# An audio tower on one core: every engine loop of the program written out as straight code

## The chip, the cores and the metric

The kernel runs on one core of one Trainium2 chip. The metric is the device time of one launch in microseconds, from inputs in HBM to outputs in HBM. Times of several launches are given as a median; the profile is of one launch.

## The reference

64 sequences of 256 samples with 128 features go through three layers. With the sizes filled in:

```python
# tokenizer: 31 overlapping patches of 16 samples (stride 8) a sequence, 2048 numbers each
h = layernorm(einsum('bnk,dk->bnd', patches, W) + b) * gamma + beta      # (64, 31, 192)

# state-space layer on z = layernorm(h), with a residual
zx = (layernorm(z) * ln_w + ln_b) @ W_in            # 192 -> 902: gate 384, x 384, B 64, C 64, dt 6
xBC = silu(causal_conv_of_4_taps(zx[x, B, C]) + conv_b)
dt = softplus(zx[dt] + dt_bias); decay = exp(-dt * exp(A_log))
for t in range(31):                                 # scan over the patches, 6 heads of 64
    state = state * decay[t] + (dt[t] * x[t])[..., None] * B[t]
    y[t] = state @ C[t] + D * x[t]
h = h + (rmsnorm(y * silu(gate)) * rms_w) @ W_out + z

# expert layer: one of three experts a sequence
n = layernorm(h)
score = softmax(mean(n, axis=1) @ Wg.T); e = argmax(score)
out = h + (gelu(n @ W1[e] + b1[e]) @ W2[e] + b2[e]) * score[e]           # 192 -> 768 -> 192
```

## The kernel before

A tile is 4 sequences of 31 patches, 124 rows. Matrix products keep their accuracy by splitting float32 operands into a high and a low part (names that end in `h` and `l`), so that one product becomes three matmuls.

**Stage one** does the tokenizer and the state-space layer. 16 tiles are worked in 8 groups of two. It is a software pipeline: `body(g)` on each engine embeds group g (`embed`), normalizes and projects group g-1 (`turn_norms`, `project`, `convolve`), mixes group g-2 (`prepare`, `blend`, `gating_y`) and finishes group g-3 (`mixed_rows`, `average`), with g from 0 to 10. The six products of the experts' weights are loaded and split in the same iterations. Rows of the result go to a scratch tensor `hid` in HBM.

**Stage two** sorts sequences by expert into 18 tiles of 4 sequences. `at(s, par)` on each engine works on several tiles at once, `par` being the parity of s, which names the buffer. On POOL `at(s)` copies the indices of tile s+3 to `idg` (L423), passes one small instruction that only keeps two others apart (`apart`, L689), gathers that tile's rows from `hid` by an indirect DMA (L426), then copies the indices of tile s-2 to `ids` (L433), again `apart`, and scatters that tile's result to the output (L437). DVE normalizes the gathered rows (`bb`, L567), copies them (`resid`, L569), ends tile s-2 in `fin` (three instructions at L550 to L553, ahead of them a load of the tile's expert number from memory into a register, `value_load`, L547) and makes the low part `hTl` of the hidden layer of tile s-1 (L577). PE transposes (L623, L656), multiplies by W1 (L613) and by W2 (L636, L643). ACT copies and does the GELU.

Engines meet by counting semaphores: each producer adds one, each consumer waits for a count that follows from g or s. PE's first work of a group's mixing waits for POOL's `deceye` (L907) and is L1473.

Order is set by hand: each engine's instructions stand in the program as the Python code emits them. Two helpers drive it, and they emit some iterations as they stand and the middle ones as a loop of the engine:

```python
for g in range(first):                 # bodies: written out
    body(g)
with eng.Fori(first, end) as g:        # a loop of the engine: g is a register
    body(g)
for g in range(end, last + 1):         # written out
    body(g)
```

In `bodies` the loop covers g = 3 to 6 on SP, POOL and ACT and g = 4 to 6 on DVE and PE. In `tiles` it covers s = 4 to 13, two to an iteration, on PE, DVE, ACT and POOL; s up to 3 and from 14 on are written out. In a loop the counts that are waited for and the places in memory that depend on g or s are held in registers, and register instructions on the engine's sequencer make them.

Of the kernel before, what the change touches and what calls it, by code (L numbers as in the profile page):

```python
# [67 lines left out]
def audio_tower(nc, x, tok_W, tok_b, tok_gamma, tok_beta, ln_w, ln_b, W_in, conv_w, conv_b, dt_bias,  # L68
# [9 lines left out]
    NG = NSEQ // (2 * SB)  # L78
# [13 lines left out]
    NT = NSEQ // SB + NE - 1  # L92
# [12 lines left out]
    with ctx:  # L105
# [279 lines left out]
            eng.wait_ge(t_mean, NG)  # L385
            eng.wait_ge(v_mean, NG)

        def tiles(eng, at, first):

            for s in range(first, 4):  # L390
                at(s, s % 2)
            with eng.Fori(0, (NT - 8) // 2) as m:
                at(2 * m + 4, 0)
                at(2 * m + 5, 1)
            for s in range(NT - 4, NT + 2):
                at(s, s % 2)

        def tile(i):
# [2 lines left out]
        def left_by(i, per=1):  # L401

            return per * (i - 1)
# [5 lines left out]
        def stage_two_pool(pool):  # L409
# [29 lines left out]
                        in_=res[:, p, :], in_offset=None,  # L439
                        bounds_check=NTOK - 1, oob_is_err=False).then_inc(c_s[p], 16)  # L440

            tiles(pool, at, -3)

        def stage_two_act(act):
            ac = nc.scalar
            averages_done(act)
            act.wait_ge(v_r, VR_LOGIT)

            ac.activation(score_exp[:, :], neg_logit[:, :], ACT.Exp, bias=neg_max[:, :], scale=-1.0,
                          accum_out=exp_sum[:, :]).then_inc(a_r, 1)  # L450
            stage_one_done(act)

            def at(s, par):
                def gelu(f):
                    act.wait_ge(t_up, 2 * s + f + 1)
                    need(act, t_h, left_by(s, 2))
                    ac.activation(hg[:, par, f * FH:(f + 1) * FH], eU[f][0:T, 0:FH], ACT.Gelu)\  # L457
                      .then_inc(a_gelu, 1)

                if tile(s + 1):  # L460
                    i, p = s + 1, (par + 1) % 2
                    act.wait_ge(t_b, i + 1)
                    need(act, t_up, left_by(i, 2))
                    ac.activation(bTh[0:DH, p, :], eB[0:DH, 0:2 * T], ACT.Copy).then_inc(a_b, 1)
                if tile(s):
                    gelu(0)
                if tile(s - 1):
                    i, p = s - 1, (par + 1) % 2
                    for f in range(2):
                        act.wait_ge(t_h, 2 * i + f + 1)  # L470
                        need(act, t_dn, left_by(i))
                        ac.activation(hTh[:, p, f * HT:(f + 1) * HT], eH[f][:, 0:HT], ACT.Copy)\  # L472
                          .then_inc(a_hh, 1)
                if tile(s):
                    gelu(1)

            tiles(act, at, -1)

        def stage_two_dve(dve):
            ve = nc.vector  # L480
# [97 lines left out]
                                         hTh[:, p, f * HT:(f + 1) * HT].bitcast(F32), ALU.subtract)\  # L578
                          .then_inc(v_hl, 1)

            tiles(dve, at, -2)

        def stage_two_pe(pe):
            te = nc.tensor
# [74 lines left out]
                if tile(s):  # L659
                    up(1, e)  # L660

            tiles(pe, at, -1)

        block = ctx.enter_context(nc.Block())

# [4 lines left out]
            eng.wait_ge(v_wi, 1)  # L670
            eng.wait_ge(v_wo, NC + 1)

        def bodies(eng, body, first, end, last):

            for g in range(first):
                body(g)
            with eng.Fori(first, end) as g:
                body(g)
            for g in range(end, last + 1):
                body(g)  # L680

        def at_index(ap, k):
# [18 lines left out]
        def _(sp):  # L701
# [63 lines left out]
                    need(sp, p_w1, 2 * (g - 1))  # L765
                    load_experts(g - 1)

            bodies(sp, body, 3, NG - 1, NG + 2)
            stage_one_done(sp)
            sp.dma_start(b2c[:, :], b2.rearrange("e d -> (e d)").partition_broadcast(T)).then_inc(c_b2, 16)  # L770

# [5 lines left out]
        def _(pool):  # L777
# [79 lines left out]
            def body(g):  # L857
# [46 lines left out]
                if live(g - 1):  # L904
# [2 lines left out]
                    st.did(gp.tensor_tensor(deceye[:, :, :],  # L907
                                            eye[:, :].unsqueeze(1).broadcast_to((T, 2 * H, NP)),
                                            dec[:, :].unsqueeze(2).broadcast_to((T, 2 * H, NP)), ALU.mult))
            bodies(pool, body, 3, NG - 1, NG + 2)  # L910
            stage_two_pool(pool)

        @block.scalar
        def _(act):
# [115 lines left out]
            act.wait_ge(v_alog, 1)  # L1031
            ac.activation(expa[:, :], alogc[:, :], ACT.Exp).then_inc(a_expa, 1)
            raw_weights_read(act)
            bodies(act, body, 3, NG - 1, NG + 1)
            stage_two_act(act)

        @block.vector
        def _(dve):
# [317 lines left out]
            dve.wait_ge(a_expa, 1)  # L1357
            ve.tensor_scalar(rate[:, :], expa[:, :], 1.0 / RATE_UNIT, None, ALU.mult).then_inc(v_wo, 1)
            raw_weights_read(dve)
            bodies(dve, body, 4, NG - 1, NG + 2)  # L1360
            stage_two_dve(dve)

        @block.tensor
        def _(pe):
# [202 lines left out]

            turn_x(0, 0, 0)
            turn_x(1, 1, 0)  # L1570
            bodies(pe, body, 4, NG - 1, NG + 2)
            stage_two_pe(pe)

# [26 lines left out]
```

## Time and profile before

| what | value |
|---|---|
| median of 3 launches | 417.58 us (417.3, 418.44, 417.58) |
| profiled launch, first to last instruction (its span) | 415.57 us |
| profiled launch, its own time with what lies around the span | not recorded apart; the median stands 2.01 us above the span |
| PE busy (matmul) | 334.2 us, 80% of the span |
| DVE busy | 260.9 us, 63% |
| POOL busy | 192.6 us, 46% |
| ACT busy | 173.1 us, 42% |
| mean granted clock of TensorE | 0.849 of full |

### The profile page before, as it was taken

Reading aid. Unit: us, or ns where it says so; the run is one execution under the profiler, and the core shown is the slowest. Engines: PE = TensorE matmul, PEld = TensorE weight load, DVE = VectorE, ACT = ScalarE, POOL = GpSimd, SP = SyncE. Lnnn points to the kernel's source line nnn. Section 1 sums busy time; section 2 is a strip of 40 time slices with the busy share of each in tenths; the row PEclk is TensorE's granted clock in tenths of the full one; section 3 lists DMA queues with packets and bytes.
Section 4 is the critical chain, followed back from the end, with each engine's and each line's share of the span. In section 5 each row is a group of like instructions: output and inputs, shape, how many; then the busy total and the mean of one; then the engine's idle time right before and its main releaser. Section 6 shows DMA issues by size and latency. Waiting matters only on the chain.

```text
span 415.6 us, 8178 instructions
## 1 busy us (share of the span) xinstructions
PE 334.2 (80%) x2236; PEld 313.9 (76%) x2237; DVE 260.9 (63%) x776; ACT 173.1 (42%) x373; POOL 192.6 (46%) x353
## 2 busy tenths in 40 slices
PE   3829879969979969969979979963308999899991
PEld 3829769959969959959969959953208988888981
DVE  0634678877977977977976877162514655566542
ACT  1611575644653653654553736210004444344430
POOL 2005354554654653663663481131055466666543
PEclk9968998978979979979969955556557999999998
DMA  8633050050050050040020000000011111111100
GB/s 227 150 103 101 3 164 3 6 160 1 25 159 5 24 158 4 21 158 4 20 58 7 20 4 24 0 9 11 18 46 29 30 38 35 34 31 30 26 16 22
DMA packets 16617, 20.62 MB, mean 50 GB/s; under 512 B 7047, under 2 KB 12821, under 8 KB 16397
## 3 DMA queue, kind: packets, MB, share of 16 engines
q1 hardware_dynamic: 12556, 17.15, 13.9%
q0 software_dynamic: 4032, 3.12, 3.2%
q8 instruction: 14, 0.23, 0.2%
q14 instruction: 15, 0.11, 0.1%
HBM read 16.83 MB, written 3.25 MB: 48 GB/s over the span
## 4 chain that ended last, share of the span: by engine, by line
PE 39%; DVE 17%; issue 14%; POOL 12%; DMA 9%; SPq 5%; ACT 2%; POOLq 1%; DVEq 1%; ACTq 0%
PE bank L1403 8%; DMA hid<-hrow 5%; DVE acc L1245 5%; PE bank L613 4%; PE bank L1401 3%; PE bank L1455 3%; PE bank L643 3%; PE bank L1473 3%; PE bank L1494 2%; POOL rows L426 2%; SPq L716 2%; DMA rows<-hid,idg 2%; PE bank L1480 2%; PE bank L1430 2%; POOL rs L833 2%
## 5 line engine op out<-in xcount | busy, mean ns | idle before, releaser
L1403 PE MATMUL bank<-WT,xTh 128*124 128x384 f32 x256 | 87.4, 396 | 0.1
L1401 PE MATMUL bank<-WT,xTl 128*124 128x192 f32 x240 | 65.4, 273 | 0.0
L1245 DVE SCALAR_TENSOR_TENSOR acc<-taps,cw,acc 128x240 f32<-128x240 f32 (+2 forms) x96 | 52.4, 545 | 5.9 <-ACT acc L980 5.9
L1403 PEld LDWEIGHTS bank<-WT,xTh 128*124 128x124 f32 x256 | 53.6, 209 | 0.3 <-issue 0.3
L1401 PEld LDWEIGHTS bank<-WT,xTl 128*124 128x124 f32 x240 | 50.8, 212 | 0.0
L643 PE MATMUL bank<-W2s,hTh 128*124 x108 | 34.2, 365 | 6.9 <-DVE hTl L577 6.7
L1455 PE MATMUL bank<-xnh,WIh 96*128 96x248 f32 x112 | 33.3, 298 | 0.0
L1455 PE MATMUL bank<-xnl,WIh 96*128 96x248 f32 x112 | 33.0, 295 | 0.0
L1455 PE MATMUL bank<-xnh,WIl 96*128 96x248 f32 x112 | 33.0, 295 | 0.0
L426 POOL DMA_INDIRECT rows<-hid,idg x18 | 25.8, 1432 | 12.3 <-issue 12.3
L437 POOL DMA_INDIRECT out<-res,ids x18 | 24.6, 1366 | 13.6 <-issue 13.6
L472 ACT ACTIVATE hTh<-bank 128x372 fp32r<-128x372 f32 x36 | 15.3, 478 | 33.7 <-PE bank L656 33.7
L613 PE MATMUL bank<-W1h,bTh 96*124 x72 | 28.0, 389 | 0.4 <-issue 0.4
L643 PEld LDWEIGHTS bank<-W2s,hTh 128*124 128x124 f32 x108 | 19.9, 185 | 10.4 <-issue 10.2
L1385 PE MATMUL bank<-ident,xraw 128*128 128x128 f32 x128 | 19.0, 295 | 9.1 <-DVE xTl L1065 9.1
L457 ACT ACTIVATE hg<-bank 124x384 f32<-124x384 f32 x36 | 17.7, 490 | 20.0 <-PE bank L613 20.0
L567 DVE TENSOR_SCALAR bb<-rows 124x192 f32<-124x192 f32 x18 | 8.5, 472 | 27.3 <-DMA rows<-hid,idg 27.2
L613 PE MATMUL bank<-W1h,bTl 96*124 x72 | 25.0, 347 | 0.0
L613 PE MATMUL bank<-W1l,bTh 96*124 x72 | 24.9, 346 | 0.0
L636 PE MATMUL bank<-W2s,hTl 128*124 x108 | 24.6, 255 | 0.0
L1385 PEld LDWEIGHTS bank<-ident,xraw 128*128 128x128 f32 x128 | 15.8, 155 | 10.8 <-DMA xraw<-in_x 7.9
L1455 PEld LDWEIGHTS bank<-xnl,WIh 96*128 96x128 f32 x112 | 23.2, 207 | 0.0
(194 smaller groups left out, 888.2 us busy)
## 6 DMA issues: line engine op xcount, KB each, us to landing
xraw<-in_x SPq DMA_DIRECT2D x16, 512.0 KB, 5.3
w1raw<-in_L_ffn_W SPq DMA_DIRECT2D x6, 288.0 KB
w2raw<-in_L_ffn_W SPq DMA_DIRECT2D x6, 288.0 KB, 3.5
wtraw<-in_L_tok_W SPq DMA_DIRECT2D x2, 768.0 KB, 7.0
hid<-hrow SPq DMA_DIRECT2D x16, 94.0 KB
wiraw<-in_L_attn_W_in SPq DMA_DIRECT2D x1, 676.5 KB, 11.4
CT<-BC SPq DMA_DIRECT2D x8, 62.0 KB, 4.0
woraw<-in_L_attn_W_out SPq DMA_DIRECT2D x1, 288.0 KB
```

What stands on the lines that cost most here:

```text
L426: gp.indirect_dma_start(out=rows[:, p, :], out_offset=None, in_=hid, in_offset=bass.IndirectOffsetOnAxis(ap=idg[:, p:p + 1], axis=0), boun ...
L437: gp.indirect_dma_start(out=out_rows, out_offset=bass.IndirectOffsetOnAxis(ap=ids[:, p:p + 1], axis=0), in_=res[:, p, :], in_offset=None, ...
L457: ac.activation(hg[:, par, f * FH:(f + 1) * FH], eU[f][0:T, 0:FH], ACT.Gelu)\
L472: ac.activation(hTh[:, p, f * HT:(f + 1) * HT], eH[f][:, 0:HT], ACT.Copy)\
L613: last = te.matmul(eU[f][0:T, 0:FH], a[0:k, par, c * T:(c + 1) * T], b[0:k, w], start=(n == 0), stop=(n == 5))
L636: te.matmul(eD[p][0:T, DM:2 * DM], hTl[:, p, c * T:(c + 1) * T], W2s[:, ds(e_down * FC + c, 1), 0:DM].rearrange("p a d -> p (a d)"), start ...
L643: last = te.matmul(eD[p][0:T, 0:2 * DM], hTh[:, p, c * T:(c + 1) * T], W2s[:, ds(e_down * FC + c, 1), :].rearrange("p a d -> p (a d)"), st ...
L1245: st.did(ve.scalar_tensor_tensor(a[:, :, back * SB:T], p[:, :, 0:T - back * SB], cw[:, i, TAPS - 1 - back:TAPS - back], a[:, :, back * SB: ...
L1385: last = te.transpose(bT[h][:, r * 128:(r + 1) * 128], xraw[:, j, (4 * h + r) * F:(4 * h + r + 1) * F], ident[:, :])
L1401: te.matmul(bE[0:T, DM:2 * DM], lo[:, t % ST, w], WT[:, t, 0:DM], start=False, stop=False, skip_group_check=True)
L1403: last = te.matmul(bE[0:T, 0:2 * DM], hi[:, t % ST, w], WT[:, t, :], start=(t == 0), stop=(t == PL - 1), skip_group_check=True)
L1455: last = te.matmul(bIn[i][:, 0:T2], w[:, c, col:col + 128], a[:, c, :], start=(n == 0), stop=(n == 5))
```

## The change

`bodies` and `tiles` no longer emit a loop: all 11 (on ACT 10) iterations of stage one and all of stage two's are emitted one after the other on every engine, with g and s as Python numbers. The work of each iteration, its order and its buffers are the same. Counts to wait for and addresses become constants of the instructions, except for the expert number of a tile, which is still loaded into a register at run time (`value_load`) on DVE and PE.

```diff
--- before.py
+++ after.py
@@ -385,14 +385,9 @@
             eng.wait_ge(t_mean, NG)
             eng.wait_ge(v_mean, NG)
 
-        def tiles(eng, at, first):
-
-            for s in range(first, 4):
-                at(s, s % 2)
-            with eng.Fori(0, (NT - 8) // 2) as m:
-                at(2 * m + 4, 0)
-                at(2 * m + 5, 1)
-            for s in range(NT - 4, NT + 2):
+        def tiles(at, first):
+
+            for s in range(first, NT + 2):
                 at(s, s % 2)
 
         def tile(i):
@@ -439,7 +434,7 @@
                         in_=res[:, p, :], in_offset=None,
                         bounds_check=NTOK - 1, oob_is_err=False).then_inc(c_s[p], 16)
 
-            tiles(pool, at, -3)
+            tiles(at, -3)
 
         def stage_two_act(act):
             ac = nc.scalar
@@ -474,7 +469,7 @@
                 if tile(s):
                     gelu(1)
 
-            tiles(act, at, -1)
+            tiles(at, -1)
 
         def stage_two_dve(dve):
             ve = nc.vector
@@ -578,7 +573,7 @@
                                          hTh[:, p, f * HT:(f + 1) * HT].bitcast(F32), ALU.subtract)\
                           .then_inc(v_hl, 1)
 
-            tiles(dve, at, -2)
+            tiles(at, -2)
 
         def stage_two_pe(pe):
             te = nc.tensor
@@ -659,7 +654,7 @@
                 if tile(s):
                     up(1, e)
 
-            tiles(pe, at, -1)
+            tiles(at, -1)
 
         block = ctx.enter_context(nc.Block())
 
@@ -670,13 +665,9 @@
             eng.wait_ge(v_wi, 1)
             eng.wait_ge(v_wo, NC + 1)
 
-        def bodies(eng, body, first, end, last):
-
-            for g in range(first):
-                body(g)
-            with eng.Fori(first, end) as g:
-                body(g)
-            for g in range(end, last + 1):
+        def bodies(body, last):
+
+            for g in range(last + 1):
                 body(g)
 
         def at_index(ap, k):
@@ -765,7 +756,7 @@
                     need(sp, p_w1, 2 * (g - 1))
                     load_experts(g - 1)
 
-            bodies(sp, body, 3, NG - 1, NG + 2)
+            bodies(body, NG + 2)
             stage_one_done(sp)
             sp.dma_start(b2c[:, :], b2.rearrange("e d -> (e d)").partition_broadcast(T)).then_inc(c_b2, 16)
 
@@ -907,7 +898,7 @@
                     st.did(gp.tensor_tensor(deceye[:, :, :],
                                             eye[:, :].unsqueeze(1).broadcast_to((T, 2 * H, NP)),
                                             dec[:, :].unsqueeze(2).broadcast_to((T, 2 * H, NP)), ALU.mult))
-            bodies(pool, body, 3, NG - 1, NG + 2)
+            bodies(body, NG + 2)
             stage_two_pool(pool)
 
 
@@ -1031,7 +1022,7 @@
             act.wait_ge(v_alog, 1)
             ac.activation(expa[:, :], alogc[:, :], ACT.Exp).then_inc(a_expa, 1)
             raw_weights_read(act)
-            bodies(act, body, 3, NG - 1, NG + 1)
+            bodies(body, NG + 1)
             stage_two_act(act)
 
 
@@ -1357,7 +1348,7 @@
             dve.wait_ge(a_expa, 1)
             ve.tensor_scalar(rate[:, :], expa[:, :], 1.0 / RATE_UNIT, None, ALU.mult).then_inc(v_wo, 1)
             raw_weights_read(dve)
-            bodies(dve, body, 4, NG - 1, NG + 2)
+            bodies(body, NG + 2)
             stage_two_dve(dve)
 
 
@@ -1568,7 +1559,7 @@
 
             turn_x(0, 0, 0)
             turn_x(1, 1, 0)
-            bodies(pe, body, 4, NG - 1, NG + 2)
+            bodies(body, NG + 2)
             stage_two_pe(pe)
```

The order of instructions on POOL shows it in stage two. One tile (s = 4) stood so in the loop, where `ISA` and `REGISTER_ALU` rows are register instructions of the sequencer, some of which also wait:

```order
L423 ISA [waits v_b]
L423 COPY idg<-idx 124x1
L424 REGISTER_ALU
L689 TENSOR_TENSOR idle<-idle 1x1 [waits p_id]
L426 DMA rows<-hid,idg 124x194
L44 ISA
L433 ISA [waits c_s0]
L433 COPY ids<-idx 124x1
L434 REGISTER_ALU
L435 ISA [waits p_is]
L689 TENSOR_TENSOR idle<-idle 1x1 [waits v_fin]
L437 DMA out<-res,ids 1984x192
```

The same tile now (line numbers of the changed file, 5 to 9 lower):

```order
L418 COPY idg<-idx 124x1 [waits v_b]
L680 TENSOR_TENSOR idle<-idle 1x1 [waits p_id]
L421 DMA rows<-hid,idg 124x194
L428 COPY ids<-idx 124x1 [waits c_s0]
L680 TENSOR_TENSOR idle<-idle 1x1 [waits v_fin,p_is]
L432 DMA out<-res,ids 1984x192
```

The six register rows of the tile are gone, and the wait for the index copy (p_is) has moved from a register row of its own onto the instruction at `apart`. The DMAs and the copies are the same.

On DVE the end of a tile in `fin` and the first `hTl` instructions stood so in the loop, from the wait for PE on:

```order
L44 ISA [waits t_dn]
L550 ISA [waits c_s0]
L550 TENSOR_TENSOR res<-bank,b2c 124x192
L61 ISA
L552 TENSOR_TENSOR res<-bank,res 124x192 [waits v_fin]
L61 REGISTER_ALU
L553 ISA [waits v_fin]
L553 SCALAR_TENSOR_TENSOR res<-res,wt,resid 124x192
L575 ISA
L577 TENSOR_TENSOR hTl<-bank,hTh 128x372 [waits t_dn,a_hh]
L575 REGISTER_ALU
L577 TENSOR_TENSOR hTl<-bank,hTh 128x372 [waits t_dn,a_hh]
```

Now:

```order
L545 ISA [waits c_s0,t_dn]
L545 TENSOR_TENSOR res<-bank,b2c 124x192
L547 TENSOR_TENSOR res<-bank,res 124x192 [waits v_fin]
L548 SCALAR_TENSOR_TENSOR res<-res,wt,resid 124x192 [waits v_fin]
L572 TENSOR_TENSOR hTl<-bank,hTh 128x372 [waits t_dn,a_hh] x2
```

Six register rows between the waits and the arithmetic are gone, and one that waits (c_s0, t_dn) remains. Ahead of this piece the load of the expert number into a register and the rows that work on it stand as before.

## Rows read from the trace of the kernel before

**Rows 1.** The page: busy time by engine, and a queue of instruction fetches (packets, MB, share).

```profile
PE 334.2 (80%) x2236; PEld 313.9 (76%) x2237; DVE 260.9 (63%) x776; ACT 173.1 (42%) x373; POOL 192.6 (46%) x353
...
q8 instruction: 14, 0.23, 0.2%
```

**Rows 2.** The chain that ended last, by line, from 300 us to the end.

```profile
by line: issue 20.5%; PE bank L613 15.4%; PE bank L643 10.1%; DMA hid<-hrow 9.7%; POOL rows L426 8.5%; DMA rows<-hid,idg 7.3%; POOL out L437 5.1%; PE bank L636 4.3%; PE bank L656 3.3%; POOL idle L689 3.1%; DVE hTl L577 2.2%; POOL idg L423 1
```

**Rows 3.** Stretches of stage two, POOL alone: us, busy (instructions), PEclk, DMA share, GB/s.

```profile
327.53:332.66 5.13, 3.55 (x6) 1.00 0.16 38
332.66:385.72 53.06, 36.12 (x60) 1.00 0.14 34
385.72:390.87 5.15, 3.54 (x6) 1.00 0.12 28
```

**Rows 4.** POOL in order of time: start us, us, instruction [idle before <-releaser].

```profile
330.40 0.18 POOL L689 TENSOR_TENSOR idle<-idle 1x1 f32<-1x1 f32 x1
...
333.82 1.42 POOL L426 DMA_INDIRECT rows<-hid,idg  x1 [0.69 <-issue]
...
351.71 0.18 POOL L689 TENSOR_TENSOR idle<-idle 1x1 f32<-1x1 f32 x1 [0.17 <-POOL ids L433]
...
365.81 1.42 POOL L426 DMA_INDIRECT rows<-hid,idg  x1 [0.68 <-issue]
...
394.26 1.37 POOL L437 DMA_INDIRECT out<-res,ids  x1 [1.48 <-issue]
```

**Rows 5.** DVE in order of time: a tile in the loop, one written out.

```profile
370.14 0.38 DVE L567 TENSOR_SCALAR bb<-rows 124x192 f32<-124x192 f32 x1 [1.87 <-DMA rows<-hid,idg]
...
372.60 0.54 DVE L577 TENSOR_TENSOR hTl<-bank,hTh 128x372 fp32r<-128x372 f32 x1
...
385.99 0.38 DVE L567 TENSOR_SCALAR bb<-rows 124x192 f32<-124x192 f32 x1 [1.54 <-DMA rows<-hid,idg]
...
387.96 0.54 DVE L577 TENSOR_TENSOR hTl<-bank,hTh 128x372 fp32r<-128x372 f32 x1
```

**Rows 6.** PE in order of time: first product by W2 of three tiles.

```profile
373.88 0.44 PE L643 MATMUL bank<-W2s,hTh 128*124 x1 [0.77 <-DVE hTl L577]
...
378.64 0.44 PE L643 MATMUL bank<-W2s,hTh 128*124 x1
...
384.29 0.44 PE L643 MATMUL bank<-W2s,hTh 128*124 x1 [0.72 <-DVE hTl L577]
```

**Rows 7.** Stage one, L1473 to L1473: us, busy (x) of PE, PEld, DVE, ACT, POOL; PEclk, DMA.

```profile
89.93:120.35 30.42, 27.39 (x203) 25.92 (x203) 24.78 (x74) 16.16 (x34) 16.29 (x28) 0.89 0.19 56
120.35:151.04 30.69, 27.56 (x203) 26.09 (x203) 24.78 (x73) 16.15 (x34) 16.45 (x28) 0.89 0.20 62
...
181.75:212.38 30.63, 27.55 (x203) 26.11 (x203) 24.71 (x73) 16.15 (x34) 16.45 (x28) 0.89 0.14 43
```

**Rows 8.** Stretches of stage one, PE alone: us, busy (instructions), PEclk, DMA.

```profile
92.80:95.75 2.95, 2.95 (x13) 0.50 0.00 0
...
119.64:126.47 6.83, 6.12 (x22) 0.50 0.31 124
...
61.08:69.15 8.07, 8.07 (x46) 0.79 0.07 28
```

**Rows 9.** The chain in order of time: one embed matmul at either clock.

```profile
124.44 0.37 PE bank L1403
...
126.86 0.20 PE bank L1403
```

**Rows 10.** Branches of stage two's loop: x, ns min/median/max, first and last start.

```profile
L392 PEldq COMPARE_BRANCH  x5: 76/208/218, 338.6 to 380.3; - x5
...
L392 POOLq COMPARE_BRANCH  x5: 40/45/50, 341.8 to 384.1; - x5
```

**Rows 11.** Waits between 332.66 and 365.81: us in total, times, longest.

```profile
POOL out L437 <- issue: 4.3, 6, 0.7
...
POOL idle L689 <- DVE res L553: 0.7, 2, 0.3
```

## The prediction

> **What bounds the kernel now.** I read the page first, then the chain of waits, then the order of time on the engines that the chain names. The page shows no engine full: PE is busy 80% of the span, DVE 63%, POOL 46% [rows 1]. So a share tells little, and the two stages are read apart, each at the place where its loops are.
>
> In stage two the chain's largest part is "issue", 20.5%, and POOL's instructions stand in it although POOL is the least busy but ACT [rows 2]. In order of time one sees why. POOL gathers and scatters one tile after the other, and each indirect DMA holds it 1.4 us with some 0.7 us ahead of it in which nothing is waited for [rows 4]. The ten tiles of the loop take 53.06 us on POOL, 5.31 each; the tile ahead of the loop takes 5.13 and the one behind it 5.15, with the same six POOL instructions a tile [rows 3]. PE does a tile in 378.64 - 373.88 = 4.76 us when it needn't wait [rows 6]. So in the loop POOL's pace is the kernel's, up to the gather at 365.81 [rows 4]. Then the chain goes over to the last gathers' way through DVE to PE: PE waits 0.77 and 0.72 us for DVE's `hTl` [rows 6], and DVE itself waits 1.5 to 1.9 us for gathered rows [rows 5].
>
> In stage one an iteration, from L1473 to L1473, takes 30.42 us where PE and DVE run written-out code (g = 3), and 30.69 and 30.63 us at the first and last of the three in the loop; all engines are busy for the same time within 0.2 us [rows 7]. So whatever the loops cost there is within 0.3 us an iteration.
>
> **The change part by part.**
>
> *POOL in stage two.* Gone from each of ten tiles are six register rows. The order of time shows one of their costs by itself: in the loop `apart` waits 0.17 us behind the copy of `ids`, since the wait is in a register row; written out there is no such wait [rows 4]. Together they cost 5.31 less the mean of 5.13 and 5.15, 5.14: 0.17 us a tile [rows 3]. The 0.7 us ahead of each DMA are the same in the loop and out of it (0.68, 0.69 at 365.81 and 333.82 in the loop) and stay. POOL is on the chain from the gather at 333.82 to that at 365.81, six tiles: 31.99 us, and 6 x 5.14 = 30.84 after, so **1.15 us** less. Bounds: nothing, if POOL at once meets another wait in each tile; 1.7 us, if all ten tiles count.
>
> *DVE at the end of stage two.* From `bb` to `hTl` DVE takes 372.60 - 370.14 = 2.46 us in the loop and 387.96 - 385.99 = 1.97 written out: 0.49 us of register work between the same instructions [rows 5]. This is behind the landing and ahead of PE's wait. PE waited 0.77 us there [rows 6], so the 0.49 come through whole: 0.28 of the wait is left. The four gathers after 365.81 come 4 x 0.17 = 0.7 earlier besides, which keeps the later ones ahead of PE's 4.76 us a tile. I take **0.45 us**; bounds 0 (PE's own work is the limit) and 0.95 (twice, at 384.29 too).
>
> *Stage one, DVE and PE.* 30.69, one row like it, and 30.63 against 30.42: 0.27 + 0.27 + 0.21 = 0.75 us for three iterations, if the loop is the whole difference [rows 7]. It isn't. TensorE's clock is low for a part of each iteration: at g = 3 it rose at 95.75, 5.82 us after L1473 at 89.93, and at g = 4 at 126.47, 6.12 us after L1473 at 120.35 [rows 7, 8]. A matmul of the embedding follows the next in 0.37 us at the low clock and in 0.20 at the full one [rows 9], so 0.30 us more of low clock cost 0.30 x (1 - 0.20/0.37) = 0.14. That leaves 0.13 an iteration for the registers, 0.4 for three, and where work starts earlier and the clock doesn't rise earlier with it, nearly half is lost again. I take **0.25 us**, bounds 0 and 0.75.
>
> *Stage one, SP, POOL and ACT, four iterations in a loop.* I cost them at nothing. Their register work is run by the sequencer while the engine waits: all three are idle for nearly half of an iteration or more (POOL busy 16.45 and ACT 16.15 of 30.69 us) [rows 7]. Without that cover it would be some 0.1 us an iteration, within the 0.75 above. SP only issues DMAs ahead of need. ACT and PE in stage two come under the same answer: both have slack while POOL sets the pace.
>
> *The branches.* POOL's takes 45 ns and runs while a DMA instruction is under way; PE's takes 208 ns, six taken in all, and PE waits behind it (in stage one for POOL and DVE, in stage two for `hTl`) [rows 10]. I cost both at nothing; at most, uncovered, POOL's five would be 0.2 us, which the 53.06 us already hold. The Trainium skill (Advanced Engine Details and Errata, Control Flow Timing) gives about 108 ns for a compare-and-branch, whatever the engine. By that figure the five on POOL would be an estimated 0.5 us instead of 0.2, and the loop would lose to branches what I put to registers; the trace has POOL's at 45, and PE's over the page's figure.
>
> *Code.* Straight code is longer and must be fetched: the one queue that moves most of it has 14 packets in the whole launch now, 0.23 MB [rows 1]. The written-out iteration from 89.93 to 120.35 was on PE and DVE no slower than the looped ones [rows 7], so I cost it at nothing.
>
> **The sum.** 1.15 + 0.45 + 0.25 = 1.85 us. Against the profiled launch's span of 415.57 this is 413.72; the median of the runs stands 2.01 us above that span, and nothing of the change lies outside it, so 417.58 - 1.85 = **415.7 us**, 0.44% less. What a measurement of this kernel can tell from no change is about 0.3%, 1.25 us, so this forecast is just outside it.
>
> **The rivals.**
>
> *POOL's place is taken by DVE.* POOL waits for `fin`'s last instruction before it scatters, and in two of six tiles it already does, 0.3 us each [rows 11]. A faster POOL asks for `fin` sooner. For it: those waits. Against it: `fin` is 0.49 us shorter as well [rows 5]. If POOL's gain is halved (0.6) and PE is the limit at the end (0), with 0.1 from stage one, 0.7 us remain: 416.9, no measurable change.
>
> *The clock falls otherwise.* In each iteration PE stands idle ahead of L1473, and the clock is low after it. At g = 2 the mean clock of the 8.07 us from L1473 on was 0.79, so low for 3.4 us, against 6.1 at g = 4 [rows 8]. An iteration with the shorter stretch saves (6.1 - 3.4) x (1 - 0.20/0.37) = 1.2 us, and there are four that could change: with all four 415.7 - 4.8 = 410.9, with one 414.5.  For it: L1473 moves by a few tenths. Against it: at g = 3 to 6 it moved as much and nothing came of it. The Trainium skill (TensorE: Matmul & The Clock Gate, Loop structure matters more than you think) says that the loop nest decides whether matmuls stay warm, and that waits between them let the clock drop. By that rule the shape of the iteration, which this change leaves, decides, and this rival would not come; the rows agree from g = 3 on.
>
> *Code arrives late: slower.* One scatter in written-out code began 1.48 us after the instruction ahead of it in place of 0.7, with nothing waited for, at 394.26 [rows 4]: 0.78 us. Among the loop's scatters from 332.66 to 365.81, six, none waits over 0.7 us [rows 11]. If it is code that comes late, and comes late again in the twenty that are now written out, it eats the gain from the third such stall on (3 x 0.78 = 2.3) and makes the kernel measurably slower from the fourth. With five: 415.7 + 3.9 = 419.6. Against it: one in sixteen written-out DMAs had it, which makes one or two more in twenty, not five.
>
> **How the numbers follow.** The forecast's case (POOL's pace and DVE's registers, 414.6 to 416.6) 0.56; DVE takes POOL's place or the gain is otherwise not there (416.6 to 417.8) 0.25; the clock falls better (411 to 414.5) 0.09; code late (417 to 420) 0.10. The likeliest gives 415.7. The range leaves out most of the clock's case below and of the late code above, together under 2 in 10: 414.0 to 418.0. Faster by over 0.3% means under 416.33: most of the first case (0.52) and the clock's, 0.61. Slower means over 418.83: most of the last, 0.08. The rest, 0.31, is no change.
>
> **What the changed profile would show.** Right: POOL's tiles 5.13 to 5.16 us apart all through, `apart` without a wait for `ids`, DVE 1.97 us from `bb` to `hTl` in every tile, stage one's iterations at 30.4 to 30.65. Wrong: POOL waiting 0.2 us or more a tile for `fin` (the first rival); a mean clock in stage one other than 0.89 an iteration (the second); idle "issue" over 1 us ahead of POOL's DMAs, or of DVE's and PE's instructions, where they had none (the third). Were stage one's iterations clearly below 30.4, I would have undervalued the registers of SP, POOL and ACT.

## The result, and the profile after

The changed kernel took 411.74 us in the median of four launches (410.96 to 411.85), the kernel before 417.44 beside it: a ratio of 0.9867 [0.9833, 0.9902] (the brackets hold its 95% interval). In six more launches, beside another group of launches of the kernel before, it was 0.9897 [0.9865, 0.9929]. That is 4.9 to 5.7 us less where 1.85 was forecast, and below the stated range of 414.0 to 418.0. The profiled launch has a span of 409.2 us and a time of 410.96.

The page, as [rows 1]: busy time by engine, and the two queues that fetch instructions.

```profile
PE 331.6 (81%) x2236; PEld 311.2 (76%) x2236; DVE 260.6 (64%) x775; ACT 172.9 (42%) x373; POOL 192.5 (47%) x353
...
q8 instruction: 19, 0.31, 0.3%
q14 instruction: 19, 0.16, 0.1%
```

DVE, ACT and POOL do the same work for the same time within 0.3 us. PE is busy 2.6 us less with the same matmuls, and the idle time of all shrank. Next the windows, from L1464 (before: L1473) to the next for g = 3 to 6, then to the first gather, to the eighth, to the eighteenth, and to the end. The columns are those of [rows 7].

```profile
89.19:119.13 29.94, 27.08 (x203) 25.59 (x203) 24.75 (x74) 16.14 (x34) 16.45 (x28) 0.90 0.19 59
119.13:149.42 30.29, 27.38 (x202) 25.93 (x203) 24.73 (x74) 16.15 (x34) 16.44 (x28) 0.89 0.21 64
149.42:179.92 30.50, 27.58 (x202) 26.14 (x202) 24.74 (x74) 16.15 (x34) 16.45 (x28) 0.89 0.21 66
179.92:208.93 29.01, 26.56 (x203) 25.02 (x203) 24.78 (x74) 16.15 (x34) 16.47 (x28) 0.91 0.13 40
208.93:300.30 91.37, 65.49 (x392) 60.92 (x392) 51.58 (x186) 28.65 (x62) 31.50 (x54) 0.67 0.04 12
300.30:328.73 28.43, 21.54 (x128) 20.40 (x129) 12.23 (x32) 10.32 (x24) 16.26 (x28) 0.78 0.14 35
328.73:379.64 50.91, 49.33 (x323) 45.70 (x322) 30.01 (x80) 21.11 (x52) 35.75 (x60) 1.00 0.15 37
379.64:409.20 29.56, 19.85 (x129) 18.43 (x127) 12.89 (x32) 7.66 (x18) 11.89 (x19) 0.87 0.08 18
```

The same stretches of the kernel before, those that [rows 7] don't have:

```profile
212.38:304.55 92.17, 68.36 (x392) 63.07 (x392) 51.62 (x186) 28.74 (x62) 31.45 (x55) 0.63 0.04 12
304.55:333.82 29.27, 21.50 (x128) 20.35 (x129) 12.23 (x32) 10.29 (x23) 16.22 (x28) 0.78 0.14 35
333.82:386.88 53.06, 48.65 (x321) 45.24 (x320) 30.42 (x81) 20.97 (x51) 36.12 (x60) 1.00 0.14 34
386.88:415.57 28.69, 19.55 (x131) 18.36 (x129) 12.70 (x32) 7.93 (x19) 11.88 (x19) 0.96 0.08 19
```

The span is 6.37 us shorter. Up to L1464 of g = 2 it is 0.57 (61.08 to 60.51), in that iteration 0.17, and DVE and PE run the same written-out code there in both. Iterations 3 to 5 give 91.82 - 90.73 = 1.09, iteration 6 alone 30.63 - 29.01 = 1.62, the way to the first gather 0.80, the first seven tiles 0.84, the ten tiles of the loop 2.15, and the end takes 0.87 back. In iteration 6 the low stretch (the time at the low clock) is half as long as in 4 and 5, as windows cut where the granted clock fell or rose show:

```profile
118.09:124.92 6.83, 6.02 (x22) 5.12 (x21) 5.18 (x12) 2.82 (x6) 5.65 (x9) 0.50 0.25 88
148.81:155.63 6.82, 6.21 (x22) 5.53 (x23) 5.42 (x13) 2.40 (x5) 5.64 (x8) 0.50 0.21 79
179.53:182.94 3.41, 3.02 (x10) 2.33 (x11) 2.00 (x8) 0.59 (x2) 2.23 (x6) 0.50 0.32 125
182.94:206.84 23.90, 22.39 (x190) 21.78 (x188) 21.99 (x63) 13.98 (x30) 13.07 (x21) 1.00 0.13 37
```

Of the 0.80 us on the way to the first gather, 0.69 lie in the next iteration, g = 7. After:

```profile
208.93:235.08 26.15, 25.16 (x186) 23.83 (x186) 20.33 (x72) 14.11 (x30) 13.09 (x26) 0.91 0.04 10
```

Before:

```profile
212.38:239.22 26.84, 25.86 (x186) 24.53 (x186) 20.33 (x72) 14.11 (x30) 13.07 (x26) 0.88 0.04 11
```

In stage two POOL and DVE do what was forecast. POOL's gathers are 5.09 us apart, `apart` (L680) no longer waits for `ids`, and DVE needs 334.94 - 332.98 = 1.96 us from `bb` to `hTl` ([rows 4, 5]; order of time):

```profile
333.81 1.42 POOL L421 DMA_INDIRECT rows<-hid,idg  x1 [0.65 <-issue]
335.25 0.19 POOL L428 COPY ids<-idx 124x1 uint32<-124x1 uint32 x1
335.52 0.18 POOL L680 TENSOR_TENSOR idle<-idle 1x1 f32<-1x1 f32 x1
336.41 1.37 POOL L432 DMA_INDIRECT out<-res,ids  x1 [0.70 <-issue]
...
338.90 1.42 POOL L421 DMA_INDIRECT rows<-hid,idg  x1 [0.65 <-issue]
```

```profile
332.98 0.38 DVE L562 TENSOR_SCALAR bb<-rows 124x192 f32<-124x192 f32 x1 [1.57 <-DMA rows<-hid,idg]
...
334.94 0.99 DVE L572 TENSOR_TENSOR hTl<-bank,hTh 128x372 fp32r<-128x372 f32 x2
```

### The profile page after: what moved, and what is told of

Its sections match the earlier page's. It is cut to its first block, busy times and chain, and to the rows that moved or that the text cites. A ratio compares the mean times of both kernels' runs of the same rounds, so it can differ in the third digit from the quotient of the medians.

```text
span 409.2 us, 7329 instructions
## 1 busy us (share of the span) xinstructions
PE 331.6 (81%) x2236; PEld 311.2 (76%) x2236; DVE 260.6 (64%) x775; ACT 172.9 (42%) x373; POOL 192.5 (47%) x353
## 4 chain that ended last, share of the span: by engine, by line
PE 35%; DVE 21%; POOL 16%; issue 10%; DMA 9%; SPq 5%; ACT 2%; POOLq 1%; DVEq 0%
PE bank L1394 8%; DVE acc L1236 7%; DMA hid<-hrow 6%; POOL out L432 4%; PE bank L1446 3%; PE bank L1392 3%; POOL rows L421 3%; PE bank L608 3%; PE bank L1464 3%; SPq L707 2%; PE bank L1485 2%; DVE dtw L1209 2%; DMA rows<-hid,idg 2%; PE bank L638 2%; POOL rs L824 2%
## 5 line engine op out<-in xcount | busy, mean ns | idle before, releaser
L1394 PE MATMUL bank<-WT,xTh 128*124 128x384 f32 x256 | 84.3, 385 | 0.1
L1392 PE MATMUL bank<-WT,xTl 128*124 128x192 f32 x240 | 63.8, 266 | 0.0
L1394 PEld LDWEIGHTS bank<-WT,xTh 128*124 128x124 f32 x256 | 51.7, 202 | 0.3 <-issue 0.3
L1392 PEld LDWEIGHTS bank<-WT,xTl 128*124 128x124 f32 x240 | 48.8, 203 | 0.0
L562 DVE TENSOR_SCALAR bb<-rows 124x192 f32<-124x192 f32 x18 | 7.3, 407 | 30.8 <-DMA rows<-hid,idg 30.7
```

Of the source, the lines that this page charges most:

```text
L1392: te.matmul(bE[0:T, DM:2 * DM], lo[:, t % ST, w], WT[:, t, 0:DM], start=False, stop=False, skip_group_check=True)
L1394: last = te.matmul(bE[0:T, 0:2 * DM], hi[:, t % ST, w], WT[:, t, :], start=(t == 0), stop=(t == PL - 1), skip_group_check=True)
```

## The experiments

The theories: **R**, register work on the engines costs more than was taken; **C**, the clock's low stretches fell otherwise; and of R, which loops hold it. "The fall" is the moment at which the granted clock drops from 1.00 to 0.50, and a ratio is a kernel's time over that of the kernel before beside it. Each kernel starts from the kernel before; engines of a stage that are written out call a helper without a loop:

```diff
+        def straight(body, last):
+
+            for g in range(last + 1):
+                body(g)
...
-            bodies(dve, body, 4, NG - 1, NG + 2)
+            straight(body, NG + 2)
```

### Stage by stage, and stage one in two halves

**Stage one alone (s1_all)**

> Only the loops of stage one are written out, those of stage two stay. The prediction's step (registers of DVE and PE 0.25 us, those of SP, POOL and ACT nothing) gives 417.5 - 0.25 = 417.2. Theory R (registers cost on every engine, about 0.35 us in each of four iterations, and 0.7 in what follows them) gives 417.5 - 2.1 = 415.4. Theory C (most of the gain of stage one is one low-clock stretch that got shorter, as in the last of the four iterations after the change, and the registers are small) gives 417.5 - 0.25 = 417.2 where every iteration has its long stretch and 1.5 less, 415.7, where one has the short one; its runs fall in two groups with a step of 1.2 to 1.5 us and a mean clock that differs with them. Both together: 413.9.

Measured: 413.38 us, ratio 0.9898 [0.9864, 0.9933], 4.3 us less. Nearest is the figure for both theories together. Its profile has one short low stretch too (iterations of 30.28, 30.50, 29.02, 29.80 us).

**Stage two alone (s2_all)**

> Only the loops of stage two are written out, those of stage one stay. The prediction's terms (POOL 1.15 us, DVE at the end 0.45) give 417.5 - 1.6 = 415.9, with POOL's gathers 5.14 us apart all through. If stage two is worth what the traces of before and after differ by (111.02 - 108.88 = 2.14 us) it is 415.4. If the first rival holds (POOL meets DVE's last instruction of a tile) 416.8. Stage one should stay as it was before: 30.4 to 30.7 us an iteration from g = 3 on; if theory C is right in that the clock's stretch can shift by chance, an iteration in it may be near 29 nevertheless.

Measured: 416.54 us, 0.9974 [0.9947, 1.0001], 1.1 us less, though the interval just holds no change. Ten tiles in 51.46 us, 5.1 apart, where the changed kernel has 50.91; the end took 29.55 us in place of 28.69, as in the changed kernel. Iterations of 30.20 to 30.62, none short.

```profile
333.49:384.95 51.46, 49.43 (x323) 45.72 (x322) 29.74 (x80) 21.13 (x52) 35.69 (x61) 1.00 0.15 37
```

**SP, POOL and ACT in stage one (s1_spa), DVE and PE in stage one (s1_dp)**

> Of stage one only the loops of SP, POOL and ACT are written out; DVE and PE keep theirs, and all of stage two. The prediction's step (these registers run while the engine waits) gives 417.5, and iterations of 30.6 to 30.7. Theory R, with the registers of POOL and ACT on the hand-offs to DVE and back, gives about half of the iterations' gain, 0.6 to 0.9 us: 416.6 to 416.9, and iterations of 30.2 to 30.5. Theory C gives 417.5 or, with one short stretch, 416.0.

> Of stage one only the loops of DVE and PE are written out; SP, POOL and ACT keep theirs, and all of stage two. The prediction's step gives 417.5 - 0.25 = 417.2 with iterations of 30.4 to 30.6. Theory R gives 0.5 to 0.8 us less than before, 416.7 to 417.0. If DVE and PE hold all of the registers' cost, 417.5 - 1.4 = 416.1 and iterations of 30.0 to 30.3. Theory C gives 417.2 or, with one short stretch, 415.7.

Measured: 413.45 us, 0.9905 [0.9873, 0.9937], and 415.83, 0.9964 [0.9944, 0.9984]. The halves don't add up: 4.2 and 1.8 us against 4.3 for both. In s1_spa the iterations are 30.02, 30.42, 30.55 and 30.58 us, 0.9 us less in four; 3.8 us lie behind them, where the clock was higher (88.41 us at 0.69, before 92.17 at 0.63):

```profile
211.36:299.77 88.41, 62.77 (x392) 58.86 (x392) 51.62 (x186) 28.54 (x62) 31.51 (x55) 0.69 0.05 12
```

The kernel before alone shows what the clock does to a launch: in 27 launches 416.2 us in the mean at a mean clock of 0.853, 417.5 at 0.849 to 0.850, 418.9 at 0.845 to 0.846. So medians of whole launches can't price a register here.

### The clock taken out of play

Ten matmuls that nobody reads fill PE's idle time ahead of L1473, in the looped and in the written-out kernel:

```diff
+            def warm(n):
+                for _ in range(n):
+                    te.matmul(bY[1][0:T, 0:T], same[:, :], ident[0:T, 0:T], start=True, stop=True)
+
             def prepare(u):
+                if not isinstance(u, int) or u > 0:
+                    need(pe, v_gate, 4 * (u - 1) + 3)
+                    warm(7)
                 pe.wait_ge(c_C, 16 * (u + 1))
...
+                need(pe, v_gate, 4 * (u - 1) + 3)
+                if not isinstance(u, int) or u > 0:
+                    warm(3)
                 pe.wait_ge(p_dt, 2 * u + 2)
-                need(pe, v_gate, 4 * (u - 1) + 3)
```

PE's wait for `v_gate` moves ahead of them.

> The changed kernel once more, beside the others on one chip and in more executions. In the runs of the kernel before of the first group the time goes with the mean granted clock of the run: 416.2 us at 0.853, 417.5 at 0.850, 418.9 at 0.846, so 1.3 us for a step of the clock. Theory R (registers alone) expects the changed kernel 5 to 6 us below the kernel before at equal mean clock. Theory C (the clock alone made what is over 1.85 us) expects 1.5 to 2.5 us at equal mean clock and the rest through a mean clock that is higher in most runs. Only the loops of stage one out: 4.3 us less in the median; only those of stage two: 1.1; so 5.4, 412.3 us, if the two add up.

Measured (the changed kernel once more): 412.56 us, 0.9897 [0.9865, 0.9929]; iterations of 30.14, 30.42, 28.95 and 29.79, one short stretch again. Five of the six launches had a mean clock of 0.845 to 0.849, no more than the kernel before, and still took 412.0 to 413.8 us: some 5 us less, as R expected. But the mean clock does not say on which work the low stretches fell, so R's price is read where the clock stays full.

> The kernel before with its loops, and with ten matmuls of 124x124 more in each iteration of stage one, seven ahead of the product of C and B and three behind it, where PE stands idle for 2.06 and 0.86 us; their result is overwritten and nobody reads it. They are to keep the clock from falling ahead of the product of decays (L1473). Theory C: the clock stays at full in most iterations, each then loses its low stretch after that line (6.1 us at 0.46 of its length is 2.8 us at most), so 404 to 410 us. If PE's idle time is not what lets the clock fall, the stretches stay and the ten matmuls cost nothing to 2 us an iteration: 417.5 to 430.

> The same ten matmuls in the changed kernel, all loops written out. If the clock stays full in both, the difference to the looped kernel with them is what waits and addresses in registers cost without any help or hindrance of the clock: by the prediction's terms 0.13 us in each of three iterations and 1.6 in stage two, 2.0 us in all; by theory R 0.35 us or more in each of four iterations, 0.7 behind them and 2.1 in stage two, 4.2 us; and the iterations differ by the same amount in all four, with no step of 1.5 us in one of them.

Measured: 410.48 us, 0.9835 [0.9787, 0.9882], and 403.22, 0.9666 [0.9628, 0.9704]. The two are some 7 us apart, more than the prediction's terms (2.0) or theory R (4.2) gave, and the first lies just above the 404 to 410 us expected of it: its launches spread from 406.1 to 411.7 us, at mean clocks of 0.904 to 0.880. Behind 231 us the clock falls in both, so these medians don't price the loops either. From 64 to 231 us the clock stays full in both, and there the iterations can be compared. Windows of g = 4 to 6 with all loops:

```profile
117.07:145.18 28.11, 27.08 (x223) 25.90 (x223) 24.80 (x74) 16.14 (x34) 16.79 (x28) 1.00 0.24 72
145.18:173.25 28.07, 27.04 (x222) 25.87 (x222) 24.80 (x74) 16.14 (x34) 16.77 (x28) 1.00 0.22 70
173.25:201.33 28.08, 27.04 (x223) 25.87 (x223) 24.82 (x74) 16.15 (x34) 16.77 (x28) 1.00 0.16 49
```

and with none:

```profile
117.19:144.92 27.73, 26.98 (x222) 25.84 (x222) 24.73 (x74) 16.09 (x34) 17.24 (x28) 1.00 0.22 67
...
172.66:200.39 27.73, 26.97 (x223) 25.84 (x223) 24.73 (x74) 16.10 (x34) 17.24 (x28) 1.00 0.14 40
```

So the loops cost 0.35 us an iteration, 1.05 in three; in g = 3, where only SP, POOL and ACT loop, nothing (27.76 and 27.74). DVE's order of time shows 0.10 of it at one spot: from `fade` to `prod`, both DVE's own, 176.36 - 175.70 = 0.66 us with registers and 175.51 - 174.95 = 0.56 without. Looped:

```profile
175.70 0.53 DVE L1132 TENSOR_TENSOR fade<-bank,later 124x372 f32<-124x372 f32 x1
176.36 0.93 DVE L1137 TENSOR_TENSOR_SCAN prod<-fade,dteye 124x372 f32<-124x372 f32 x1
```

Written out:

```profile
174.95 0.52 DVE L1142 TENSOR_TENSOR fade<-bank,later 124x372 f32<-124x372 f32 x1
175.51 0.93 DVE L1147 TENSOR_TENSOR_SCAN prod<-fade,dteye 124x372 f32<-124x372 f32 x1
```

In one such iteration of the loop DVE's sequencer runs 72 register rows that the written-out code doesn't have, 3.3 us in all by their own durations; only 0.35 of it shows.

> The kernel with the ten matmuls more an iteration and with DVE's loop of stage one written out; SP, POOL, ACT and PE keep theirs, and all of stage two. Beside 28.08 to 28.10 us for iterations 4 to 6 with all loops and 27.73 with none, both at full clock. If DVE's registers hold the 0.35 us, 27.75 to 27.85; if they are PE's, 28.05 to 28.1; if each has a share, between.

> The same with PE's loop of stage one written out instead of DVE's. If PE's registers and taken branches hold the 0.35 us, iterations 4 to 6 of 27.75 to 27.85 us; if they are DVE's, 28.05 to 28.1.

One launch each: 402.93 and 410.49 us. DVE's loop written out gives the whole 0.35, PE's nothing:

```profile
118.14:145.87 27.73, 26.97 (x223) 25.85 (x223) 24.63 (x74) 16.05 (x34) 17.06 (x28) 1.00 0.23 73
```

```profile
117.56:145.66 28.10, 27.07 (x223) 25.89 (x223) 24.82 (x74) 16.15 (x34) 16.77 (x28) 1.00 0.23 69
```

> The kernel with the ten matmuls more an iteration, and of its loops only those of SP, POOL and ACT in stage one written out. Without the ten matmuls these three gave 4.0 us. If that was the clock alone, iterations 4 to 6 take 28.05 to 28.1 us at full clock as with all loops; if the registers of POOL and ACT have a share, 27.73 to 28.0, and with 4.0 us in four iterations they would be far below 27.73.

One launch: 405.79 us; iterations of 28.09, 27.84 and 27.84. One iteration is as with all loops, two show a share: the loops of SP, POOL and ACT hold 0.24 us in two iterations of three, but only while DVE loops; with DVE's written out they cost nothing (27.73 us in warm_dve as with no loop). That looks like a hand-over that either side can shorten, though no row shows at which place. It is 0.5 us, not the 4.0 of s1_spa; most of those lie where s1_spa's clock was higher.

### The hand-over in stage two

> Only POOL's loop in stage two is written out; DVE, PE and ACT keep theirs there, and all of stage one. The prediction's POOL term gives 417.5 - 1.15 = 416.4 and gathers 5.14 us apart; with all loops of stage two out the median was 1.1 us less, 416.5, so by it POOL's loop is the whole gain of stage two. If instead DVE's registers (2.46 us from bb to hTl) hold POOL up by its wait for DVE's last instruction of a tile, the gathers stay over 5.2 us apart and the time within 0.4 us of before.

Measured: 417.36 us, 0.9996 [0.9967, 1.0025]. Ten tiles take 52.70 us, no less than in the ten profiles that keep all loops of stage two (52.5 to 53.2). The prediction's first rival, POOL meeting DVE, shows in part: in two of the ten tiles POOL waits for `res`, 0.9 us together, of the 1.2 us that these tiles take over s2_all's 51.46. One of the two:

```profile
333.42 0.18 POOL L694 TENSOR_TENSOR idle<-idle 1x1 f32<-1x1 f32 x1 [0.41 <-DVE res L558]
```

> Stage two with the loops of POOL and of DVE written out, those of ACT and PE kept, and all of stage one. With POOL's alone the gathers came by turns 5.12 and 5.35 us apart, since POOL waited up to 0.41 us for DVE's res in every second tile. If it is the hand-over between these two that set the pace, the ten tiles between the 8th and the 18th gather take 51 us as with all loops out (53.06 before, 52.7 with POOL's alone) and the time is 416 or below. If PE's or ACT's loop holds DVE up, they take over 52 us and the time stays near 417.4.

Measured: 415.77 us, 0.9977 [0.9949, 1.0005], which the launches can't tell from the kernel before; but there is no wait for `res`, and the ten tiles take what they take with all loops of stage two out (51.46):

```profile
333.32:384.84 51.52, 49.48 (x324) 45.75 (x323) 29.65 (x80) 21.39 (x52) 36.09 (x60) 1.00 0.14 36
```

### One loop back, one loop out

> The changed kernel with one loop back: DVE's of stage one. At full clock DVE's registers cost 0.35 us in each of iterations 4 to 6, those of the other engines nothing. Theory D (DVE's 0.35 us also decide when PE resumes after the clock has fallen, and so whether a low stretch is the short one): iterations 4 to 6 of 30.4 to 30.7 us, no short stretch up to g = 6 in most runs, 412.3 + 1.05 + 1.0 to 1.5 = 414.4 to 414.9. The registers without the clock: 412.3 + 1.05 = 413.4. If the loops of SP, POOL and ACT made the gain, as the 4.0 us of the kernel with only these written out suggest: under 412.8.

> The kernel before with one loop written out: DVE's of stage one. The registers alone: 417.3 - 1.05 = 416.3. Theory D: the short stretch comes in some iteration in most runs, 1.0 to 1.5 us more, 414.8 to 415.3, as with DVE's and PE's loops out (415.8). If DVE's loop doesn't matter where the clock falls in every iteration: 417.2.

Measured: 413.37 us, 0.9883 [0.9863, 0.9903], and 414.73, 0.9920 [0.9891, 0.9948]. The first median is the registers' figure and not theory D's. Its ratio, though, is that of the changed kernel (0.9867 and 0.9897), so launches don't show that DVE's loop costs anything there. A short stretch came at g = 4, which D didn't expect, but after an iteration in which DVE is written out in every kernel. The second is D's figure to 0.1 us, and its interval (2.2 to 4.6 us less) leaves out the registers alone, 1.05. The profiles can be put in one order by how far L1473 stands behind the fall of the clock:

| kernel | L1473 behind the fall, us, from g = 3 on | low stretch after the last one |
|---|---|---|
| before | 1.01, 0.71, 0.68, 0.67, 0.58 | 6.8 |
| s2_all | 1.57, 1.05, 0.85, 0.73, 0.63 | 6.8 |
| s2_pd | 1.08, 0.76, 0.68, 0.66, 0.58 | 6.8 |
| s2_pool | 0.74, 0.61, 0.63, 0.61, 0.55 | 3.4 |
| s1_dve | 0.78, 0.64, 0.55 | 3.4 |
| s1_dp | 1.69, 1.04, 0.69, 0.50 | 3.4 |
| s1_spa | 1.79, 1.09, 0.79, 0.62, 0.48 | 3.4 |
| s1_all | 1.10, 0.66, 0.44 | 3.4 |
| changed kernel | 1.82, 1.04, 0.61, 0.39 | 3.4 |
| changed kernel again | 1.38, 0.80, 0.51 | 3.4 |
| undo_dve1 | 0.78, 0.46 | 3.4 |

All stretches ahead of the last were 6.8 us long. The falls come 30.72 us apart (118.09, 148.81, 179.53 in the rows above), most iterations take less, so PE resumes ever nearer behind the fall. From 0.76 us down, L1473 creeps up by at most 0.13 us an iteration with all loops of stage one, and by 0.22 with none. In these profiles the stretch was short at 0.55 us or less, long at 0.58 or more, and the iteration (g up to 6) with the short one took some 29.0 us. A short stretch pays twice: the next fall comes 27.3 us after the last one (179.53 to 206.84), L1473 then stands 2.1 to 2.3 us behind it, and the next iteration is short as well: 29.76 to 29.82 us where it is one of g = 5 or 6, and the 0.69 us of g = 7 in the changed kernel. That the distance decides is read from this order; no run moved L1473 alone.

Two iterations (g = 4) at the same distance show what DVE's and PE's loops cost there; s2_all, with them, 1.05 us behind the fall:

```profile
120.40:150.92 30.51, 27.38 (x202) 25.91 (x203) 24.79 (x73) 16.15 (x34) 16.46 (x28) 0.89 0.21 65
```

s1_dp, without them, 1.04 us behind it:

```profile
119.99:150.36 30.37, 27.39 (x203) 25.94 (x203) 24.72 (x74) 16.16 (x34) 16.28 (x28) 0.89 0.21 64
```

### Where the clock is full in most of both stages

More matmuls that nobody reads, in the last groups and ahead of stage two's first tiles (six, six and twelve, then twelve and eight), into banks that are free there; the ten an iteration are left out in the last group. A low stretch of 30.7 us ahead of stage two stays in all three kernels:

```diff
+                if isinstance(g, int) and g == NG:
+                    warm_late(6)
                 if live(g - 1):
                     turn_norms(g - 1)
+                if isinstance(g, int) and g >= NG and live(g - 2):
+                    warm_late(6 if g == NG else 12)
...
             pe.wait_ge(p_w1, 2 * PIECES)
+            warm_two(12)
```

> All loops written out, and matmuls that nobody reads wherever PE stands idle between the third group and the first tiles of stage two: the ten an iteration as before (not in the last group, where they came in the way by some 2 us), six ahead of the norms and six ahead of blend when no embedding is left, twelve a group later, twelve and eight ahead of the first tiles of stage two. The kernel with only the ten an iteration has 403.2 us and a low clock from 231 to 306 us but for 7. If the work behind the embeddings is bound by PE (8 us of projections and 6 of output products at the low clock, each at most halved), 394 to 399 us; if the chain there runs over the other engines, 401 to 403; if the matmuls come in the way, over 404.

> The kernel before, all loops kept, with the idle matmuls of the fastest version (392.8 us with all loops written out), so that the clock is at full in nearly all of both stages. What the loops then cost is registers and branches alone: 3 x 0.35 us of DVE in stage one and the ten tiles of stage two, 53.06 - 50.91 = 2.15 us, 3.2 in all: 396.0 us. If the clock helped or hindered more than that, the difference is over 4.5 or under 2 us.

> The same with three of the nine loops written out: DVE's in both stages and POOL's in stage two. By the experiments so far these hold the whole gain: 392.8 us as with all nine, at most 0.4 more; iterations of 27.73 us and gathers 5.09 to 5.12 us apart. If PE's branches, or ACT's and SP's loops, have a share where the clock is at full: 393.5 to 395.

Measured: 392.82 us, 0.9445 [0.9408, 0.9482] with all loops written out; 399.46, 0.9564 [0.9525, 0.9602] with all kept; 394.01, 0.9423 [0.9402, 0.9444] with three written out. By its ratio the last is as fast as with all nine; its median lies where other loops have a share. Its iterations take 27.74 to 27.76 us and its ten tiles 51.38, against 27.73 and 51.03, so three of nine loops hold all but some 0.4 us of what loops cost at full clock. All kept cost some 5 us by the ratios, over the 3.2 expected. Looped and written out, five iterations and the ten tiles of each; looped:

```profile
61.56:202.42 140.86, 136.11 (x1102) 130.19 (x1102) 122.96 (x353) 80.62 (x170) 82.36 (x137) 0.99 0.20 61
313.10:366.29 53.19, 48.58 (x321) 45.26 (x320) 30.67 (x81) 20.98 (x51) 36.12 (x60) 1.00 0.14 34
```

Written out:

```profile
60.80:200.45 139.65, 135.72 (x1102) 129.64 (x1102) 122.77 (x353) 80.50 (x170) 83.89 (x137) 0.99 0.20 64
310.95:361.98 51.03, 48.84 (x324) 45.88 (x323) 30.52 (x81) 21.26 (x52) 36.03 (x60) 1.00 0.15 37
```

The two profiles differ by 396.4 - 390.7 = 5.7: 0.76 ahead of g = 2, 1.21 in five iterations, 0.08 to the first gather, 0.10 in the first tiles, 2.16 in the ten, 1.39 at the end. There the clock fell in the looped kernel while PE was still at the last tiles:

```profile
386.43:389.85 3.42, 3.31 (x12) 2.91 (x12) 0.00 (x0) 0.00 (x0) 1.39 (x2) 0.50 0.11 28
```

So here too the loops cost 3.2 us: 1.05 of the 1.21, in g = 4 to 6, and 2.16. The 1.39 at the end goes with that fall; the 0.76 ahead of g = 2 come before any loop and are no part of the loops' cost.

## Why the prediction was wrong

- **The step that failed** is that of stage one, DVE and PE: "That leaves 0.13 an iteration for the registers". Stage one alone gave 4.3 us (s1_all) where the sum has 0.25. At full clock DVE's registers cost 0.35 us an iteration, 1.05 in all, over the upper bound of 0.75. The working compared g = 3 with g = 4 to 6 under a clock that is low for a part of each iteration, and there most of it doesn't show: at the same distance behind the fall an iteration takes 30.51 us with the loops (s2_all) and 30.37 without DVE's and PE's (s1_dp), 0.14 apart, about the 0.13 worked out. So the reading was right for these iterations and wrong as a price: the sum stopped at tenths an iteration, while each tenth brings L1473 nearer to the next fall, until one stretch is short and two iterations gain at once. Registers alone, 3.2 us, would have made 414.4 us, inside the range. Of what carried the profiled launch below it, 2.0 us go with the clock and 1.2 stay open (the sum below).
- **The clock falls otherwise** was a rival at 0.09 with 1.2 us for one iteration and against it that "nothing came of it" at g = 3 to 6. In the three profiles with all of stage one written out (the changed kernel's two and s1_all) it came once each, for about 1.5 us and some 0.7 in the next iteration, so this rival was dismissed too lightly. The measured time lies in its band (411 to 414.5), but by its own sum one such iteration gives only 414.5. The Trainium skill (TensorE: Matmul & The Clock Gate, Loop structure matters more than you think) says that the loop nest and the waits in it decide; the runs agree in that filling PE's waits kept the clock at full from 64 to 231 us, but by it alone this rival would not have come.
- **POOL's 1.15 and DVE's 0.45 us**: the ten tiles gave 2.15, all ten and not six, over POOL's upper bound of 1.7. But they aren't two terms. POOL's loop alone gave nothing beyond the spread of the profiles, POOL's and DVE's together 1.54 (53.06 to 51.52); the forecast's first rival names a part of the mechanism. The last 0.5 of the 2.15 came only where stage one's loops of SP, POOL, ACT and PE were written out too (50.9 to 51.0 us in five profiles, 51.4 to 51.5 in three with these four kept); why is open. The end did not give 0.45 but took 0.87 back; the mean clock there was 0.87 after 0.96.
- **SP, POOL and ACT at nothing** holds at full clock while DVE is written out, as in the changed kernel. The forecast's sign against it did come, an iteration clearly below 30.4 (29.94 at g = 3), but it misleads: L1464 stood 1.82 us behind the fall there, L1473 1.01 in the kernel before, and at full clock that iteration takes 27.74 us without loops and 27.76 with them. **Branches at nothing** was not measured by itself; with PE's loop of stage one out alone, its branches with it, iterations stayed at 28.1 us.
- **Code late** did not come: q8 has 19 packets for 14, and the one scatter with 1.48 us ahead of it is there again, once, at 387.29, some 7.5 us behind the eighteenth gather as before, so it belongs to its place, and the twenty that are now written out have none.
- **The sum**, in the profiled launch: 1.05 + 2.15 = 3.2 us are loops at their price at full clock; the step of iteration 6 beyond its 0.35 is 1.3, and 0.7 more came in the iteration behind it. The remaining 1.2 (0.74 up to g = 3, 0.39 that iterations 3 to 5 gave besides, 0.11 and 0.84 around the first gather, less 0.87 at the end) has no loop behind it at full clock, and the runs don't tell how much of it would come in every launch. Where L1473 stands behind the fall at g = 3, from 0.74 to 1.82 us, stayed open too.

## What to carry to other kernels

Price a loop's registers with the slow clock out of the way: fill TensorE's idle time with matmuls that nobody reads, in both kernels, and compare the iterations. Write out the loops of the engines that hand over to each other on the path, together: here three of nine (DVE's two and POOL's in stage two) did nearly all, and POOL's in stage two alone gave nothing measurable. TensorE's low clock was the larger prize: the last filler took 4.6% off the changed kernel (0.9445 against 0.9897), the loops 1.0 to 1.3% off the kernel before.

## What the runs showed of the hardware

- Ten matmuls of 124x124 in 2.9 us of idle time an iteration kept the granted clock at 1.00 for 167 us where an iteration had 0.89 to 0.91, and an iteration that took 29.9 to 30.5 us with a long low stretch took 27.7.
- Behind long low stretches (6.8 us) the falls came 30.72 us apart, whether the iteration took 30.3 or 30.7, and 27.3 apart behind a short one (3.4 us). So a gain of tenths an iteration can come as a step of 1.5 us later.
- DVE's 72 register rows of an iteration, 3.3 us by their own durations, lengthened it by 0.35 us at full clock; POOL's and ACT's by nothing while DVE's code was straight.
- Launches of the kernel before took 416.2 us in the mean at a mean clock of 0.853 and 417.5 at 0.849 to 0.850.
